# A query projection two steps earlier, and maxima ahead of the low half in the drain

**Trace summary.** The page is one execution under the profiler, slowest core; times in us unless marked ns, Lnnn a source line. Parts: engine busy times, 40 slices in busy tenths (PEclk is TensorE's granted clock), DMA queues, the critical chain, the costliest instruction groups (busy, mean ns, idle before and its releaser), DMA issues.

```text
span 2210.8 us, 37846 instructions
## 1 busy us (share of the span) xinstructions
PE 2129.0 (96%) x14872; PEld 1971.3 (89%) x14872; DVE 1860.4 (84%) x2378; ACT 1011.3 (46%) x1413; POOL 649.0 (29%) x525
## 2 busy tenths in 40 slices
PE   7999968999999999999999999999999999999996
PEld 6999957888998999899989999999989998999886
DVE  7999968889878887888788878887888888887887
ACT  4788742334443444344434444444434443444334
POOL 0444447656321332133212421142214321331000
PEclk9999989999999999999999999999999999999998
DMA  3544256544322332233223322233223322332211
GB/s 117 186 153 157 71 173 218 165 145 160 107 95 97 110 115 91 91 106 122 94 95 99 127 92 96 96 120 104 92 96 116 109 92 95 110 110 91 85 59 39
DMA packets 90368, 248.55 MB, mean 112 GB/s; under 512 B 10208, under 2 KB 34400, under 8 KB 88032
## 3 DMA queue, kind: packets, MB, share of 16 engines
q1 hardware_dynamic: 67456, 176.45, 24.3%
q0 software_dynamic: 20288, 68.17, 9.3%
q10 hardware_dynamic: 2464, 1.71, 0.3%
HBM read 208.54 MB, written 37.75 MB: 111 GB/s over the span
## 4 chain that ended last, share of the span: by engine, by line
PE 75%; DVE 6%; issue 2%; ACT 1%; POOL 0%; DVEq 0%; ACTq 0%
PE l_acc L965 10%; PE l_acc L967 10%; PE l_acc L966 10%; PE l_score L897 10%; PE l_score L899 10%; PE l_score L898 10%; PE l_extra L897 5%; PE l_extra L899 5%; PE l_extra L898 5%; DVE l_pt_lo L1081 1%; DVE l_ring L1189 1%; DVE l_ring L1166 1%; DVE x L1215 1%; PE l_extra L914 1%; PE l_extra L910 1%
## 5 line engine op out<-in xcount | busy, mean ns | idle before, releaser
L965 PE MATMUL l_acc<-l_vp_hi,l_pt_hi 128*128 128x258 f32 x2048 | 587.2, 287 | 22.9 <-DVE x L1215 22.0
L842 POOL TENSOR_TENSOR l_w_lo<-w_raw,l_w_hi 128x512 fp32r<-128x512 f32 x182 | 302.5, 1662 | 1031.8 <-ACT l_w_hi L997 1030.4
L967 PE MATMUL l_acc<-l_vp_hi,l_pt_lo 128*128 128x258 f32 x2048 | 579.9, 283 | 0.0
L966 PE MATMUL l_acc<-l_vp_lo,l_pt_hi 128*128 128x256 f32 x2048 | 577.4, 282 | 0.0
L1017 ACT ACTIVATE l_ring<-l_ring 128x1024 f32<-128x1024 f32 x164 | 174.0, 1061 | 542.5 <-DVE l_ring L1189 542.4
L965 PEld LDWEIGHTS l_acc<-l_vp_hi,l_pt_hi 128*128 128x128 f32 x2048 | 389.4, 190 | 29.1 <-issue 26.1
L897 PE MATMUL l_score<-l_qt_hi,l_kt_hi 128*128 128x512 f32 x1024 | 406.7, 397 | 3.3 <-DVE l_ring L1166 2.2
L899 PE MATMUL l_score<-l_qt_hi,l_kt_lo 128*128 128x512 f32 x1024 | 403.7, 394 | 0.0
L898 PE MATMUL l_score<-l_qt_lo,l_kt_hi 128*128 128x512 f32 x1024 | 403.5, 394 | 0.0
L966 PEld LDWEIGHTS l_acc<-l_vp_lo,l_pt_hi 128*128 128x128 f32 x2048 | 391.4, 191 | 1.6
L967 PEld LDWEIGHTS l_acc<-l_vp_hi,l_pt_lo 128*128 128x128 f32 x2048 | 389.6, 190 | 0.0
(11 more groups left out here) (186 smaller groups left out, 4220.4 us busy)
## 6 DMA issues: line engine op xcount, KB each, us to landing
l_bias_t<-bias_scratch SPq DMA_DIRECT2D x224, 512.0 KB, 3.2
l_adj_n<-in_adj_dram SPq DMA_DIRECT2D x8, 2048.0 KB, 8.1
at_scratch<-l_raw SPq DMA_DIRECT2D x64, 256.0 KB, 2.2
l_bias_t<-at_scratch SPq DMA_DIRECT2D x32, 512.0 KB, 4.0
bias_scratch<-l_bias_t POOLq DMA_DIRECT2D x32, 512.0 KB, 4.0
w_raw<-in_L_gnn_Wv_dram POOLq DMA_DIRECT2D x64, 256.0 KB, 3.2
w_raw<-in_L_gnn_Wq_dram POOLq DMA_DIRECT2D x62, 256.0 KB, 3.2
w_raw<-in_L_gnn_Wk_dram POOLq DMA_DIRECT2D x56, 256.0 KB, 3.2
```

Source lines behind the costliest of these rows:

```text
L842: nc.gpsimd.tensor_tensor(lo, w_raw_tile(w), hi.bitcast(f32), ALU.subtract).then_inc(w_lo_pool, 1)
L965: nc.tensor.matmul(acc[:, t, 0:VW], pt_hi[p % 2][:, rc, rows], v_hi, start=first, stop=False)
L966: nc.tensor.matmul(acc[:, t, 0:D], pt_hi[p % 2][:, rc, rows], v_lo, start=False, stop=False)
L967: last = nc.tensor.matmul(acc[:, t, 0:VW], pt_lo[p % 2][:, rc, rows], v_hi, start=False, stop=end)
```

**Starting point.**

- median of 3 runs: 2213.86 us
- profiled execution: 2212.89 us
- its span: 2210.8 us
- PE busy (matmul): 2129.0 us, 96%
- DVE busy: 1860.4 us, 84%
- ACT busy: 1011.3 us, 46%
- POOL busy: 649.0 us, 29%
- chain that ended last: PE 75%, DVE 6%, issue 2%, ACT 1%

**Reference program.**

```python
def _L1_gnn_ref(x, spatial_encoding, edge_encoding, Wq, Wk, Wv, Wout):
    H = 8
    n, d = x.shape
    h = Wq.shape[1] // d
    scale = d ** (-0.5)
    q = (x @ Wq).reshape(h, n, d)
    k = (x @ Wk).reshape(h, n, d)
    v = (x @ Wv).reshape(h, n, d)
    a = jnp.einsum('hnd,hmd->hnm', q, k) * scale
    a = a + spatial_encoding + edge_encoding
    mask = spatial_encoding == 0.0
    a = jnp.where(mask, -1000000.0, a)
    a = jax.nn.softmax(a, axis=-1)
    a = jnp.where(mask, 0.0, a)
    out = jnp.einsum('hnm,hmd->hnd', a, v)
    out = out.transpose(1, 0, 2).reshape(n, h * d)
    return out @ Wout

x = _layernorm(x + _L0_gnn_ref(x, adj, adj, ...))
x = _layernorm(x + _L1_gnn_ref(x, adj, adj, ...))
```

**Modification.** The first half of query block 3's projection moves from step 21 to step 19 of each head. In the drain (`step >= PAIRS`), DVE evacuates the extra products (the last unit's maxima, and a step later its shift) right after the first subtraction, ahead of the low half, and the first subtraction of the last unit comes right behind the shift. The wait on `shifted` orders the new shift behind the subtractions that read the old one.

```diff
     K_EARLY = C - 2
-    Q_AT = {2: ((1, 0), (1, 1)), 13: ((2, 0),), 14: ((2, 1),), 21: ((3, 0),), 22: ((3, 1),), 28: ((4, 0),), 29: ((4, 1),)}
+    Q_AT = {2: ((1, 0), (1, 1)), 13: ((2, 0),), 14: ((2, 1),), 19: ((3, 0),), 22: ((3, 1),), 28: ((4, 0),), 29: ((4, 1),)}
...
                 elif kind == "shift":
+                    if a == UNITS - 1:
+                        dve.wait_ge(shifted, a * C)
                     nc.vector.tensor_copy(shift[:], extra[n % 2][:]).then_inc(x_free, 1)
...
                 if 0 <= step - BEHIND < PAIRS - TAIL:
                     subtract_max(step - BEHIND)
-                elif PAIRS - TAIL <= step - BEHIND + 1 < PAIRS:
+                if step >= PAIRS:
+                    for item in extras(step):
+                        extra_lo(item)
+                if PAIRS - TAIL <= step - BEHIND + 1 < PAIRS:
                     subtract_max(step - BEHIND + 1)
                 if j == LAG - C and u >= 2:
                     take_output(u - 2)
...
-                for item in extras(step):
+                for item in extras(step) if step < PAIRS else ():
                     if item not in early:
                         extra_lo(item)
-                if step - BEHIND + 1 == PAIRS - TAIL:
-                    subtract_max(PAIRS - TAIL)
```

**Outcome.** Run time went down by 0.73%.

| | before | after |
|---|---|---|
| median | 2213.68 us (4 runs, 2213.49 to 2215.0) | 2197.99 us (4 runs, 2196.68 to 2199.13) |
| ratio | | 0.9927, 95% interval 0.9915 to 0.9939 |
| profiled execution | 2212.89 us | 2196.68 us |
| its span | 2210.8 us | 2194.9 us |
| PE / DVE busy | 96% / 84% | 97% / 85% |

The kernel is 15.7 us faster. The lines of the changed kernel are numbered up to two higher than those of before from line 1115 on, so L1217 is L1215 of before, the taking of the output.

What follows compares the result with a forecast made beforehand. The prediction took PE as the pace, 96% of the span busy, and aimed at its waits. Its terms, the move and the drain, summed to 2213.9 - 10.5 - 2.9 = 2200.5 us, between 2195.5 and 2208.

Steps and rivals of the forecast that it cites:

- the first term: Attention heads: query product moved from step 21 into PE's wait at step 19, 10.5 us off.
- the second: Drain: maxima, shift copy and first subtraction put into two DVE idle gaps, 2.9 us off the end.
- Eight of the ten shorter waits belong to step 19: PE waits for taken output: ten of 1.6 us each outside the drain, eight of them at step 19, one per head.
- I take 10.5: Gain of the move in eight heads: at most 11.4 us, 9.6 by the chain near the span's end, 10.5 taken.
- DVE can bear it: Step 19: DVE idles 0.89 us in a step without extra work; the query's low half costs it about 0.6.
- The strongest way to the other side: Step 21 paced by DVE, step 19's low half delaying bias additions 0.6 us, drain giving nothing: 2218.7 us; slower 0.04.
- The drain, 2.9 us: Drain: maxima (about 1.0 us) and shift copy with first subtraction (about 1.9) fill two DVE gaps of 2.21 us.

**Why the prediction was right.**

2200.5 us was forecast, in a range of 2195.5 to 2208, and 2197.99 measured. The direction, the mechanism and the order of the two terms held. Of the 2.5 us between forecast and median, by the stages of the two traces, 1.5 is the first term, which was sized too small, 0.1 the second, and 0.9 was in no term.

*The main cause.* At step 19 of each of heads 1 to 7 PE stood 1.45 us (from start to start, less the usual pitch) until DVE had taken a finished unit's output out of the accumulator. The query product put there holds PE for 1.45 us, and step 21, from which it came, got 1.45 us shorter: 10.1 us in heads 1 to 7, and 1.9 in head 0. With the move alone the kernel took 2202.23 us, 11.2 less than before. That it is the wait which was filled, and not the relief of step 21, two kernels show from either side: with the new drain and the product in step 20, as bare but without the wait, the time was 2212.31 us, where the new drain without any move took 2211.34 and the kernel before 2213.47; and with nothing moved but the output taken ahead of the subtraction in its step, so that the wait ended 1.1 us earlier, it was 2204.02 us. With both halves of the product in step 19 the time was 2199.74 us: the second half found no wait left.

*Eight of the ten shorter waits belong to step 19.* PE waited 11 times for a taken output, and the forecast put the longest (6.0 us) in the drain and eight of the others at step 19. Right: the ten are step 19 of all eight heads, and step 27 of head 0 and of the last head.

*"I take 10.5", of at most 11.4 us.* So much was forecast for the move, with 8 x 1.43 us, the length of the product in eight heads, as its bound. This is the term that was mis-sized; it measured 12.0 us (10.1 + 1.9). Two things in it were off. First, the stand was put at 1.2 us a head from the chain of waits, and the bracket on the waiting matmul says 1.29; but modelled ends overlap the next instruction, and from start to start PE lost 1.45 us, so the whole product was covered. Second, the bound of 1.43 us a head does not hold in head 0. There PE stood 3.59 us in the kernel before (first line) and 2.17 in the changed one (second line):

```profile
445.25 0.55 PE L965 MATMUL l_acc<-l_vp_hi,l_pt_hi 128*128 128x258 f32 x1 [3.59 <-DVE x L1215]
444.37 0.36 PE L965 MATMUL l_acc<-l_vp_hi,l_pt_hi 128*128 128x258 f32 x1 [2.17 <-DVE x L1217]
```

In the kernel before, the granted clock of TensorE fell to half at the end of this stand. Busy times by stretch in head 0, kernel before:

```profile
core 0: us, PE busy (x) PEld busy (x) DVE busy (x) ACT busy (x) POOL busy (x), PEclk, DMA share, GB/s
443.00:445.00 2.00, 0.00 (x0) 0.00 (x0) 1.93 (x7) 1.81 (x2) 2.00 (x1) 0.88 0.01 4
445.00:447.00 2.00, 1.75 (x8) 1.78 (x9) 1.97 (x3) 0.29 (x1) 0.69 (x2) 0.50 0.10 33
447.00:449.00 2.00, 2.00 (x11) 2.00 (x11) 1.63 (x2) 0.00 (x0) 0.00 (x0) 0.50 0.97 264
449.00:451.00 2.00, 2.00 (x18) 1.91 (x17) 0.00 (x0) 0.00 (x0) 0.00 (x0) 0.50 0.59 227
```

and of the changed kernel, same columns:

```profile
442.00:444.00 2.00, 0.20 (x2) 0.00 (x0) 1.93 (x7) 1.69 (x2) 2.00 (x1) 1.00 0.01 4
444.00:446.00 2.00, 1.63 (x13) 1.66 (x14) 1.97 (x3) 1.41 (x3) 1.30 (x3) 1.00 0.04 14
446.00:448.00 2.00, 2.00 (x23) 1.90 (x22) 2.00 (x2) 0.00 (x0) 1.76 (x1) 1.00 0.96 265
```

PEclk of 0.50 is the lower of the two levels, 1.2 GHz, and 1.00 the upper, 2.4 GHz. The starts of the 24 matmuls of the value product in step 19 spread over 450.33 - 445.25 = 5.08 us before and 447.2 - 444.37 = 2.83 us after, when the clock stayed at 1.00. Not all of this was kept: two new waits of PE, of 0.73 and 0.41 us, came up later in head 0. That part of head 0's 1.9 us lies here is read from the traces, not tested alone. In all four traces with a stand of 3.59 to 3.61 us there the clock fell, and in the two with 2.17 and 2.19 us it did not. The length of the stand alone does not decide it: with the output taken ahead of the subtraction 2.45 us were left, and the clock fell; and at step 27 of the same head it fell beside a stand of 2.12 us, in the kernel before and in the changed one. The Trainium skill, in "TensorE: Matmul & The Clock Gate", Part 1 on the clock gate, says that the throttled state is the default and activity releases it; the trace of the kernel before agrees, with 0.50 behind the stand of 3.59 us and 1.00 again from 451.3 us on, with PE at work since 445.25.

*"DVE can bear it."* The forecast let DVE make one more low half, that of the query, in step 19. Right, but only just. It cost 0.6 us as forecast, and the low half of the exponentials before it took 2.32 us in place of 1.22, with POOL at work on a weight's low half at the same time, which the forecast did not have. DVE's bias addition in step 20 came 0.2 us late, and the next step made it good.

*The strongest way to the other side* that the forecast named (step 21 paced by DVE, and the next bias addition delayed by 0.6 us in eight heads, 2218.7 us) did not occur: the 1.45 us of step 21 came off in full in each of heads 1 to 7, and the delay was 0.2 us and was made good.

*The drain, 2.9 us* by the maxima, the shift and the first subtraction put into two gaps of DVE. Right: 59.56 to 56.59 us, 3.0 us, in the two traces. DVE, waiting twice for ACT's high half, did them in those gaps, and reached the take of the second last unit's output 3.3 us earlier; PE's value product of the last unit, which waits for it, began 21.1 us after the last bias addition in place of 24.4. With the drain's change alone the kernel took 2211.34 us, 2.1 less than before (its drain took 57.5 us in the trace, in part at the lower clock). With the maxima alone moved ahead, the first gap shrank from 2.21 to 1.20 us, the second stood at 2.21, and PE's value product of the last unit began 23.3 us after the last bias addition, between the 24.4 of before and the 21.1 of the changed kernel.

*What was in no term:* 0.9 us of the difference of the two traces lies ahead of the attention loop, where the code is the same; traces of six other kernels scatter there by 1.5 us. It is chance, and it makes the difference of the two traces larger than what the change gave.

**What to carry to other kernels.**

Where an in-order engine sets the pace, look for the place where it stands regularly, and move work of the same length that is ready by then just ahead of the waiting instruction; the work has to come from a step without such a stand, and a second piece gains nothing once the stand is full. Size the stand from start to start of neighbouring matmuls, less their usual pitch, not from modelled ends. In a drain, where the slow part is a chain through several engines, put the short independent pieces ahead of the operation that waits.

**What the runs showed of the hardware.**

VectorE (DVE in the views) and GpSimd (POOL) slowed each other. In step 19 of the changed kernel POOL's low half of a weight began while DVE had the running maximum in hand, and DVE's next low half took 2.32 us. The timelines of POOL and of DVE:

```profile
1146.56 2.03 POOL L842 TENSOR_TENSOR l_w_lo<-w_raw,l_w_hi 128x512 fp32r<-128x512 f32 x1 [27.12 <-ACT l_w_hi L997]
1147.36 2.32 DVE L1081 TENSOR_TENSOR l_pt_lo<-l_ring,l_pt_hi 128x1024 fp32r<-128x1024 f32 x1
```

POOL ended at 1148.59. Of DVE's 2.32 us, 1.23 lie beside it, and the same operation takes 1.22 us alone (at most 1.23 in all 132 of this trace with no POOL work beside them), so nearly the whole overlap was lost. POOL's operation took 2.03 us, where the 12 of this trace with no DVE work beside them took 1.31 to 1.32. The Trainium skill, in "GPSIMD Engine Reference", section 8, Key points, says that GpSimd shares its SBUF interfaces with VectorE and that they contend where a VectorE instruction has two SBUF inputs, as this one has. The trace agrees. It cost no time in the end: with the query's low half it used up DVE's 1.40 us of slack in that step, and the 0.2 us that were over were made good in the next.

The granted clock in the drain differs from run to run of the same drain code, and the length of the drain with it. With the old order PE began the last unit's value product 24.4 us after the last bias addition in each of three traces (the kernel before, the move alone, the output taken ahead of the subtraction), and with the new order 21.0 to 21.1 us after it in each of four. From there to the end it took 35.2 to 36.6 us. The mean granted clock of the first 7 us of that stretch was 0.80 in the kernel before, where the rest took 35.2 us, 0.76 in the changed kernel (35.5), 0.65 with the move alone (36.1) and 0.57 with the new drain and the product in step 20 (36.5). So the new order is worth 3.3 to 3.4 us at the start of that product, whichever traces are compared, and whole drains can be compared only at like clock: 59.6 to 56.6 (0.80 and 0.76), or 60.5 to 57.5 (0.65 and 0.57). What sets the moment at which the clock falls, no run here tells.
